# The first attention batch's front moved from its own stretch to beside the previous layer's last batches

### What does this kernel compute?

```python
# layer 1, its last part (per batch): MLP with residual
x = x + gelu(rmsnorm(y) @ w1 + b1) @ w2 + b2
# layer 2 (per batch)
h = layer_norm(x, g1, b1) * (1 + scale) + shift
q, k, v = h @ Wq, h @ Wk, h @ Wv            # 16 heads of 16
q, k = rope(q), rope(k)
p = softmax(q @ k.T / 4)                    # 512 x 512 for each head
x = x + gate1 * ((p @ v) @ Wo)
x = x + gate2 * (gelu(mod(layer_norm(x)) @ W1) @ W2)
# layer 3, constants that depend on its parameters alone
Lam_bar = exp((Lam_re + 1j*Lam_im) * exp(log_step))
B_bar = ((Lam_bar - 1) / Lam)[:, None] * (B_re + 1j*B_im)
```

### Which lines change?

The code of layer 2 becomes an object `att` with one function per engine that takes a list of stages. The `*_BESIDE` tables say after which turn of the layer 0/1 block which stages of batch 0 (and the norm of batch 1) are done. Layer 2's block then starts at step 0. The tiles they need (`FRONT_TILES`) lie over layer 0's setup space for the whole kernel up to layer 3, batch 0 uses PSUM banks 0, 1, 4 and 5, and the odd batches' `qT`, `kT` take the place in `arena_b` that the even ones had. The `s5p` chain goes from VectorE to GpSimd, in other buffers, and its inputs are loaded earlier; projection weights and rotary tables are loaded ahead of the other layer 2 weights. Layer 3's weights are loaded after the last batch's second score pass, where it was the last but one.

```diff
 POOL_TURN = (
-    ("rgg", 0, 1), ("sgn", 1, 3), ("s5p", 1, -3), ("hw", 0, 2), ("sgn", 2, 3), ("rms", 0, 4), ("sgn", 3, 3), ("mx", 0, 5), ("s5p", 0, -2),
+    ("rgg", 0, 1), ("s5p", 1, 1), ("s5p", 2, 1), ("s5p", 3, 1), ("s5p", 4, 1), ("sgn", 1, 3), ("hw", 0, 2), ("sgn", 2, 3), ("rms", 0, 4), ("sgn", 3, 3), ("mx", 0, 5),
...
+SP_BESIDE = ((("dup", 0, 0), ("dup", 1, 0)), (("nkeep", 0, 0), ("nkeep", 1, 0)))
+POOL_BESIDE = {
+    ("x2", 3, B - 1): (("clear", 0, 0),),
+    ("xb", 3, B - 3): (("ln1", 0, 0),),
+    ("s5p", 4, B - 1): (("ones", 0, 0),),
+    ("xb", 3, B - 1): (("ln1", 0, 1),)}
...
+PE_BESIDE = {
+    ("pre", 1, B - 1): (("turn", 0, 0), ("turn", 1, 0)),
+    ("f2", 7, B - 3): (("qkv", 0, 0),),
+    ("dots", 0, B - 1): (("qkv", 1, 0),),
+    ("merge", 0, B - 1): (("qturn", 0, 0),),
+    ("f1", 0, B - 2): (("kturn", 0, 0),),
+    ("merge", 1, B - 1): (("qkv", 2, 0),),
+    ("f1", 1, B - 2): (("qturn", 1, 0),),
+    ("merge", 2, B - 1): (("kturn", 1, 0), ("qkv", 3, 0)),
+    ("f1", 2, B - 2): (("qturn", 2, 0),),
...
+    ("f1", 5, B - 2): (("kturn", 3, 0),),
+    ("f2", 4, B - 2): (("s", 0, 0), ("s", 1, 0)),
...
+    ("f2", 7, B - 2): (("s", 6, 0), ("s", 7, 0)),
+    ("f1", 0, B - 1): (("s", 8, 0), ("s", 9, 0), ("s", 10, 0)),
+    ("f1", 1, B - 1): (("s", 11, 0), ("s", 12, 0)),
...
+    ("f2", 7, B - 1): (("s", 46, 0), ("s", 47, 0))}
+DVE_BESIDE = {
+    ("x3", 0, B - 3): (("ln1", 0, 0),),
+    ("x3", 1, B - 3): (("xn", 0, 0),),
+    ("x3", 2, B - 3): (("rope", 0, 0), ("split", 0, 0)),
+    ("merge", 0, B - 1): (("rope", 1, 0), ("split", 1, 0)),
...
+    ("x3", 2, B - 2): (("s", 0, 0), ("s", 1, 0), ("s", 2, 0), ("s", 3, 0), ("s", 4, 0), ("s", 5, 0)),
+    ("x3", 3, B - 2): (*(("s", n, 0) for n in range(6, 16)), ("npart", 0, 0), *(("s", n, 0) for n in range(16, 24)), ("nkeep", 0, 0),
+                       *(("s", n, 0) for n in range(24, 32)), ("npart", 1, 0), ("s", 32, 0)),
...
+    ("x3", 3, B - 1): (("s", 46, 0), ("s", 47, 0), ("npart", 2, 0), ("xn", 0, 1))}
...
 # pool, stage s5p: t = 0 angles; t = 1, 2 the doublings; t = 3 coefficients; t = 4 products
+                            for k in range(DOUBLINGS // 2) if t == 1 else range(DOUBLINGS // 2, DOUBLINGS):
+                                w = 2 ** k
+                                step.link(gp.tensor_scalar(tmp[:, 0:w], sinT[:, 0:w], sn[:, k:k + 1], None, ALU.mult))
+                                step.link(gp.tensor_scalar(cosT[:, w:2 * w], cosT[:, 0:w], cs[:, k:k + 1], None, ALU.mult))
+                                step.link(gp.tensor_tensor(cosT[:, w:2 * w], cosT[:, w:2 * w], tmp[:, 0:w], ALU.subtract))
+                                step.link(gp.tensor_scalar(tmp[:, 0:w], cosT[:, 0:w], sn[:, k:k + 1], None, ALU.mult))
+                                step.link(gp.tensor_scalar(sinT[:, w:2 * w], sinT[:, 0:w], cs[:, k:k + 1], None, ALU.mult))
+                                step.link(gp.tensor_tensor(sinT[:, w:2 * w], sinT[:, w:2 * w], tmp[:, 0:w], ALU.add))
...
 # pe
+                    if (stage, t, e) == ("pre", 1, B - 1):
+                        pe.wait_ge(x2_ready.sem, x2_ready.at(e, T))
+                        pe.wait_ge(front_loaded, 16 * 5)
+                    att.pe(pe, PE_BESIDE.get((stage, t, e), ()))
...
 # dve
+                    if (stage, t, e) == ("x3", 0, B - 3):
+                        dve.wait_ge(x2_ready.sem, x2_ready.at(B - 1, T))
+                        dve.wait_ge(x3_ready.sem, x3_ready.at(0, T))
+                        dve.wait_ge(front_loaded, 16 * 5)
+                    att.dve(dve, DVE_BESIDE.get((stage, t, e), ()))
...
 # layer 2
     def turns():
-            for b in range(-1, B + 1):
+        for b in range(B + 1):
             yield from attention_order(b)
```

More of the change, by code:

```diff
@@ new lines @@
+ACT_BESIDE = {
+    ("z", 1, B - 1): (("turn", 0, 0), ("turn", 1, 0)),
+    ("gsq", 1, B - 1): (("qkv", 0, 0), ("qkv", 1, 0)),
+    ("ssq4", 0, B - 1): (("qturn", 0, 0),),
+    ("gelu", 0, B - 2): (("kturn", 0, 0),),
+    ("ssq4", 1, B - 1): (("qkv", 2, 0),),
+    ("gelu", 1, B - 2): (("qturn", 1, 0),),
+    ("ssq4", 2, B - 1): (("kturn", 1, 0), ("qkv", 3, 0)),
+    ("gelu", 2, B - 2): (("qturn", 2, 0),),
+    ("gelu", 3, B - 2): (("kturn", 2, 0),),
+    ("gelu", 4, B - 2): (("qturn", 3, 0),),
+    ("gelu", 5, B - 2): (("kturn", 3, 0),)}
@@ new lines, in _ @@
+                            step.link(gp.memset(sgnum[NS:P, :], 1.0))
+                            step.link(gp.tensor_tensor(ex[:, 0:1], euler[:, 0:1], lam[:, 2:3], ALU.pow))
+                            step.link(gp.tensor_tensor(ex[:, 1:2], lam[:, 0:1], ex[:, 0:1], ALU.mult))
+                            step.link(gp.tensor_tensor(decay, euler[:, 0:1], ex[:, 1:2], ALU.pow))
+                            step.link(gp.tensor_tensor(ex[:, 2:3], lam[:, 1:2], ex[:, 0:1], ALU.mult))
+                            for k in range(DOUBLINGS):
+                                last = gp.tensor_scalar(ang[:, k:k + 1], ex[:, 2:3], float(2 ** k), None, ALU.mult)
@@ new lines, in _ @@
+                            step.link(last)
+                            step.link(gp.tensor_scalar(turns[:], ang[:], 1.0 / TWO_PI, ROUND, ALU.mult, ALU.add))
+                            step.link(gp.tensor_scalar(turns[:], turns[:], ROUND, None, ALU.subtract))
+                            step.link(gp.tensor_scalar(cs[:], turns[:], -TWO_PI_HI, None, ALU.mult))
+                            step.link(gp.tensor_tensor(ang[:], cs[:], ang[:], ALU.add))
+                            step.link(gp.tensor_scalar(cs[:], turns[:], -(TWO_PI - TWO_PI_HI), None, ALU.mult))
@@ L1011, in _ @@
                         root(rstd4[:], ms4[:], 1.0 / D, 1e-6, ssq4[:], rstd4_ready)
+                    att.pool(pool, POOL_BESIDE.get((stage, t, e), ()))
             @block.scalar
@@ L1779, in layer2 @@
         prob = sb("prob", [P, 2, T, L])
         gu = sb("gu", [P, KF, L])
-        early = arena_c[:].bitcast(BF16).rearrange("p (i h l) -> p i h l", i=2, h=8)
-        part = sb("part", [P, 2, HEADS, 3, HD], BF16)
-        xn, xT = sb("xn", [P, T, D]), sb("xT", [P, KD, L])
-        rc, rs = (xn[:, 2 * i:2 * i + 2, :].rearrange("p a (h d) -> p (a h) d", d=HD) for i in range(2))
         tokens, turned_over = sb("tokens", [P, T, D]), sb("turned_over", [P, KD, L])
-        ou, add1 = arena_b[:, 2 * half_b:2 * half_b + L], view(arena_b, 2 * half_b + L, 2, D)
@@ new lines, in bf, with x_tile, value_bank, mlp_bank @@
+    def bf(a):
+        return psum[:, a, :].bitcast(BF16)
+    def x_tile(e, t):
+        return x_res[:, (e * T + t) * D:(e * T + t + 1) * D]
+    def value_bank(g):
+        return 5 if g == NG - 1 else 6
+    def mlp_bank(e, t):
+        return 5 + t % 2 if e == B - 1 else 5 if t < 2 else 1
+    def turn_bank(e, n):
+        return n + (6 if e else 4)
+    def qk_bank(e):
+        return 6 if e else 4
+    def v_bank(e):
+        return 7 if e else 5
+    def max_bank(e, n):
+        return 5 if e == 0 and n < 2 else 7
@@ new lines, in sync @@
+    def sync(sp, items):
+        for stage, n, e in items:
+            if stage in ("gate1", "gate2"):
+                i = 0 if stage == "gate1" else 1
+                done = (add1_ready, add2_ready)[i]
+                if e:
+                    sp.wait_ge(done.sem, done.at(e, 0))
+                sp.dma_start(gate[i][:], mod2[e:e + 1, i * D:(i + 1) * D].to_broadcast([P, D])).then_inc(gate_loaded[i].sem, 16)
+            elif stage == "dup":
+                sp.wait_ge(early_ready.sem, early_ready.at(e, T * (n + 1)))
+                if e >= 2:
+                    sp.wait_ge(st_ready.sem, st_ready.at(e - 2, UNITS))
+                cols = slice(n * (L // 2), (n + 1) * (L // 2))
+                for i, copies in enumerate((Q_ROWS, K_ROWS)):
+                    for to, at, many in copies:
+                        for odd in range(2):
+                            sp.dma_start((qT, kT)[i][e % 2][to:to + many, odd:HEADS:2, cols],
+                                         early[odd * PRE + at:odd * PRE + at + many, i, :, cols]).then_inc(dup_loaded.sem, 16)
+            elif stage == "nkeep":
+                sp.wait_ge(nT_ready.sem, nT_ready.at(e, n + 1))
+                for j in range(MROWS):
+                    sp.dma_start(qT[e % 2][SROWS + j:SROWS + j + 1, n * HGROUP:(n + 1) * HGROUP, :],
+                                 nT[j * HGROUP:(j + 1) * HGROUP, :]).then_inc(nm_loaded.sem, 16)
@@ L1868, in _, with pool @@
+    def pool(pool, items):
+        for stage, n, e in items:
+            if stage == "clear":
                 nc.gpsimd.memset(half[:], -0.5).then_inc(half_ready, 1)
@@ new lines, in pool @@
+            elif stage == "ones":
+                if e:
+                    pool_chain.link(nc.gpsimd.memset(v[1][:], 1.0))
+                nc.gpsimd.memset(kT[e][SROWS:SROWS + MROWS, :, :], 1.0).then_inc(ones_ready, 1)
+                pool.wait_ge(ones_ready, e + 1)
+            elif stage in ("ln1", "stats2"):
```

(172 more changed lines are left out.)

938 lines of the change are left out of this document (377 added, 561 removed), and 17 rows, old and new, of tables (ACT_TURN, DVE_TURN, PE_TURN, POOL_TURN).

### What did one profiled run look like?

One profiled execution on the slowest core, in us unless ns is written; L12 is line 12 of the kernel. 1 busy time (PEld: TensorE's weight loads), 2 busy tenths in 40 slices (PEclk: granted clock), 3 DMA queues, 4 the chain that ended last, 5 costly groups with the idle time before them and its releaser, 6 DMA issues. The chain is left out here.

```text
span 2066.0 us, 25670 instructions
## 1 busy us (share of the span) xinstructions
PE 1786.0 (86%) x8463; PEld 1057.7 (51%) x8463; DVE 1365.8 (66%) x2947; ACT 1109.4 (54%) x2117; POOL 582.1 (28%) x775
## 2 busy tenths in 40 slices
PE   2376577999999999658989999999999998599998
PEld 1155355766767666413344545454444445367666
DVE  5746888988887553467877686868686721675650
ACT  6634667877876553114575657575656573122221
POOL 0235746755654421020000101010101101244442
PEclk9756788999999999857999999999999999699999
DMA  9440000000000020033030303030303003100000
GB/s 374 117 138 2 26 1 19 19 1 19 14 4 11 11 73 1 16 61 61 5 64 4 64 4 64 5 64 5 64 5 64 4 6 102 41 11 21 11 21 21
DMA packets 94422, 83.57 MB, mean 40 GB/s; under 512 B 9881, under 2 KB 87842, under 8 KB 94034
## 3 DMA queue, kind: packets, MB, share of 16 engines
q1 hardware_dynamic: 94192, 81.91, 14.6%
q10 hardware_dynamic: 98, 0.03, 0.0%
HBM read 51.26 MB, written 5.09 MB: 27 GB/s over the span
## 5 line engine op out<-in xcount | busy, mean ns | idle before, releaser
L2117 DVE TENSOR_REDUCE l_small<-l_psum 128x1 f32<-128x512 f32 x512 | 329.8, 684 | 137.9 <-PE l_psum L2079 132.9
L1905 ACT ACTIVATE l_prob<-l_psum 128x512 f32<-128x512 f32 x512 | 286.4, 596 | 229.5 <-PE l_psum L1956 226.2
L1894 POOL TENSOR_TENSOR k_x_res<-k_x_res,k_arena_a 128x256 f32<-128x256 f32 x32 | 23.2, 726 | 469.1 <-DVE k_arena_a L2161 469.1
L1965 PE MATMUL l_psum<-l_prob,l_v 128*32 128x512 f32 x1024 | 138.1, 612 | 0.2
L2026 PE MATMUL l_psum<-k_arena_a,l_gu 128*128 128x256 f32 x512 | 134.1, 390 | 0.7 <-ACT l_gu L1921 0.7
L2079 PE MATMUL l_psum<-k_arena_b 96*128 96x512 bf16 x256 | 105.1, 444 | 22.8 <-DMA k_arena_b<-k_arena_c 12.0
L88 PE MATMUL l_psum<-l_turned_over,k_arena_a 128*128 128x512 f32 x256 | 120.4, 596 | 4.2 <-ACT l_gu L1921 4.2
L1338 PE MATMUL l_psum<-l_w_f,k_arena_b 128*128 128x256 f32 x512 | 118.6, 380 | 1.0 <-ACT k_arena_b L1152 1.0
L88 PE MATMUL l_psum<-k_arena_b,l_w_f 128*128 128x512 f32 x256 | 119.5, 600 | 0.0
L88 PE MATMUL l_psum<-l_hT,k_arena_b 128*128 128x512 f32 x256 | 117.3, 605 | 0.9 <-ACT l_hT L2314 0.9
L2368 PE MATMUL l_psum<-k_arena_b,l_gu 128*128 128x256 f32 x512 | 113.2, 379 | 0.0
(11 more groups left out here) (380 smaller groups left out, 3835.4 us busy)
## 6 DMA issues: line engine op xcount, KB each, us to landing
su_raw<-in_L_cond_wa SPq DMA_DIRECT2D x6, 1536.0 KB, 21.9
k_arena_b<-k_arena_c SPq DMA_DIRECT2D x32, 192.0 KB, 3.5
k_x_res<-in_x SPq DMA_DIRECT2D x1, 4096.0 KB, 19.4
k_arena_b<-k_arena_c SPq DMA_DIRECT2D x32, 128.0 KB, 3.2
out<-k_x_res SPq DMA_DIRECT2D x8, 512.0 KB
l_mod_mlp<-mod SPq DMA_DIRECT2D x8, 384.0 KB, 3.6
l_qT<-k_arena_c SPq DMA_DIRECT2D x16, 192.0 KB, 3.5
l_kT<-k_arena_c SPq DMA_DIRECT2D x16, 192.0 KB, 3.2
```

Source lines behind the costliest of these rows:

```text
L1894: pool.tensor_tensor(x_tile(e, n), x_tile(e, n), add2[:], ALU.add).then_inc(x_ready.sem, 1)
L1905: act.activation(prob[:, s % 2, j, :], psum[:, 2 + n % 2, :], ACT.Exp, scale=float(HD) ** -0.5).then_inc(exp_ready.sem, 1)
L1965: last = pe.matmul(psum[j * BLOCK:(j + 1) * BLOCK, 4, :], v[e % 2][:, kt, at:at + BLOCK], prob[:, n % 2, j, :], start=(kt == 0), stop=(kt ...
L2117: dve.tensor_reduce(mx[:, n % T, n // T:n // T + 1], psum[:, n % 2, :], AX.X, ALU.max).then_inc(max_ready.sem, 1)
```

### How long did it take before?

| | |
|---|---|
| median of 3 runs | 2064.86 us (2064.7 to 2066.64) |
| profiled execution | 2067.85 us, span 2066.0 us |
| PE busy | 1786.0 us (86%) |
| DVE busy | 1365.8 us (66%) |
| ACT busy | 1109.4 us (54%) |
| POOL busy | 582.1 us (28%) |

### What did the forecast say?

TensorE was taken to bound the end of the layer 0/1 block, with nothing full at layer 2's start. Sum: 2065 - 89 + 30 + 9 + 5 = 2020 us, range 2000 to 2040 us.

### Faster or slower?

Change in run time: -1.6%.

The changed kernel took 2031.59 us, the median of 4 runs (2025.5 to 2036.4), against 2064.78 us (2062.78 to 2066.64): a ratio of 0.9838, 95% interval 0.9804 to 0.9871, or 33 us less. The profiled execution took 2035.37 us, with a span of 2033.6 us.

The account below looks back on a forecast made before the run.

Parts of the forecast that it names:

- What leaves the path: Start of layer 2, 851 to 940 us, first attention batch prepared alone: these 89 us go; the barrier before them stays.
- TensorE's moved work: Beside layer 1 on a full TensorE: four projections, 48 score rows of 0.26 us and transposes return, about 30 us.
- GpSimd's chain: Scan setup moved from VectorE to GpSimd, some 80 linked steps ahead of the norm's root: 31 us, 38 with memset.
- the delay: The norm's root behind GpSimd's moved scan setup and memset comes about 9 us late.
- Waits for early weights and copies: Waits for the early-loaded weights and for the copies add about 5 us.
- That the queues would hide nothing: In-order queues make VectorE's 58, copies' 12 and GpSimd's 31 us serial: 101 against 89 us, 2077 us; slower 0.04.
- The maxima fit beside the products: VectorE's maxima, 33 us, fit beside the last batch's two products, 28 us before and some 38 with score rows.

Follow-up runs that it names:

- the reordered one: Changed kernel with GpSimd's scan constants and ones memset moved behind the fourth root and the last batch's residual adds; 2008.96 us, in later timings 2014.22 and 2013.17 us.

### Why was the prediction right, and which term of it was off?

The forecast was 2020 us, from 2000 to 2040; the kernel took 2031.59 us. The main cause of the gain: the first attention batch's front no longer runs alone. From the end of layer 1's last batch to layer 2's first transposed score it was 91.5 us (845.9 to 937.4 us) and is 5.3 us (902.6 to 907.9 us, the barrier), 86 us less. 57 us of that come back beside layer 1, and 20 of those are one wait. The last 3 us of the 32.4 us between the two spans lie behind that first score; no run looked for their cause.

- **What leaves the path** was put at 89 us; it was 86 us.
- **TensorE's moved work** (four projections, transposes, 48 score rows) was put at 30 us. From GpSimd's cosine root of the last batch to the fourth norm's root behind it the kernel is 30.7 us longer, of which 20.15 us are the gap and 10.6 us two projections and the transposes. From there to the last batch's two products it is 5.5 us longer, with eight rows and some of the lower clock. The two products with 40 rows took 45.0 us (857.6 to 902.6) where they took 30.4 (815.5 to 845.9), about 15 us for 40 rows and not 10. The rows were priced by TensorE's own time alone; the third row of most groups of three also waited 0.57 us for a maximum. The other two projections lie ahead of the cosine root and are 5.6 us by their rows. That root came 5.9 us later (783.3 against 777.4 us), but it came at 775.0 to 784.2 us in the traces of the other versions, so that agreement shows nothing. Together, without the gap and 1.5 us for the clock behind it, the moved work is about 35 us. That is an estimate, good to some 3 us: the granted clock around the cosine root was 0.50 in the trace before and 1.00 in the one after.
- **GpSimd's chain** (layer 3's scan constants and a memset, ahead of the fourth root) is the term that was mis-sized. The prediction put its steps at 31 us, 38 with the memset, against 29 us in which GpSimd was free, and the delay at 9 us. The free time was right: 28.2 us from the end of the cosine root (784.3) to when ScalarE had the fourth root's input ready (812.5). The chain was not: the constants took 41.8 us and the memset 6.9 us, 48.7 in all, and TensorE stood still for 20.15 us. Behind the gap its clock was at the lower level for some 6 us. From the fourth root to the first transposed score it was 74.9 us, against 73.5 us without a gap, so I put that at 1.5 us more. Two runs show the cause: with the memset alone moved behind the root the kernel took 2022.72 us (the changed kernel beside it 2029.59), and with the scan constants moved behind it too 2008.96 us, with no gap in the trace.
- **Why the chain was longer than thought.** A step of 128x256 with a per-partition factor took 0.92 us, and one of 128x512 1.58, above the 0.7 allowed, and there is about 0.1 us between two linked steps. Beside VectorE's splits some of the small steps took more than twice their time (0.70 us for 128x2, 0.29 elsewhere): the constants took 41.8 us there and 37.4 us in the later place, where VectorE has little of this work.
- **Waits for early weights and copies** were put at 5 us. No such wait of TensorE is in the trace: VectorE waited 4.04 us for the rotary tables and TensorE went on with other work meanwhile. The first score row, at 849.0 us, waited for no copy, and with the gap gone and the row at 819.9 us it still waited for none.
- **The sum.** The forecast was 12 us short. The delay accounts for 11 of them. The rest cancels, which is luck: 3 us less left the path, the moved work was some 5 us more and the clock 1.5 us, against 5 us for waits that did not come and 3 us won behind the first transposed score.
- **That the queues would hide nothing**, so that VectorE's 58 us, the copies and GpSimd's steps would be paid one after the other, was the strongest way to be slower. It did not come. The maxima fit beside the products: VectorE was busy 31.4 of 46 us there.
- **How much the rows alone are worth:** with the scan constants behind the root the kernel took 2014.22 us, and with its 48 score rows also put back to layer 2's start 2032.28 us, timed beside it, 18 us more. There TensorE's granted clock is 0.50 and VectorE's maxima set the pace, as before the change. The rows took 35.6 us there (37.1 us before the change), so beside layer 1 they cost about 18.

### What carries over to other kernels?

When work is moved onto an engine that looks idle, write down what stands behind it in that engine's queue and when it is due, not how idle the engine is: 48.7 us of work before one small root cost 20 us of TensorE, and with the same work behind it TensorE had no such wait. Price a chain of tiny linked steps from rows of that engine, widest steps included, and put long GpSimd operations where VectorE has no casts or scalings. When rows of one engine go round two banks and wait for another engine's results, look at the third of a group. One more bank took that wait away here; the gain, 6.0 us from the fourth root on, came only with the memset moved out of the way.

### What did the runs show of the hardware that was not expected?

- A GpSimd memset of only 3 partitions (3x8192 bf16, 6.92 us) stops certain VectorE operations until it ends. With the 54 doubling steps of the sine and cosine tables left out of GpSimd's chain, so that the memset came early, a cast from f32 to bf16 of 128x512 took 6.38 us instead of 0.43. With three PSUM banks for the score rows and the scan constants behind the root, a scaling of 128x16 to bf16 took 3.75 us instead of 0.17; both ended within 0.3 us of the memset. Maxima and additions that read from PSUM ran beside the memset at their usual 0.69 and 0.42 us, and so did an addition of two SBUF tiles (128x512, 0.69 us). The Trainium skill, page "SBUF — State Buffer", section "Who interferes with whom", states that copies, casts and tensor_scalar in VectorE's two-port modes share a port pair with GpSimd, that the one that issues first holds it for its whole instruction, and that reductions on this chip never contend. The traces agree for a cast, a tensor_scalar and four maxima; a copy between SBUF tiles beside the memset is in none of them, and neither is the port itself.
- It works the other way too: small GpSimd steps beside VectorE's splits took up to 0.83 us (128x8) where they took 0.31 with the chain behind the root. Which VectorE operation held each of them was not taken apart.
- After the 20.15 us in which TensorE did nothing, the granted clock was 0.50 from 836 to 840 us and 1.00 again from 844 us: four f32 transposes took 1.12 us instead of 0.60 to 0.66. From the fourth root to the first transposed score the three versions with such a gap took 74.9 to 75.1 us and the reordered one 73.3 to 73.5, so a gap cost 1.4 to 1.8 us more than its length here. They differ in GpSimd's work behind the root too, so the clock's own share is not shown.
